# The output projection of the first three token tiles moved into the attention drain, with half-size weight splits and rows normalised ahead of the router in late tiles

## What was changed

- The output projection of row tiles 0 to 2 is made in the drain: 48 steps of three products of 512 columns, one step a turn from turn 4 on, into the banks of the q projection. Their attention output is loaded in the last pair and the drain, split there, and the sums with `h` are stored back to `h`.
- `Wo` and the expert matrix are loaded by column blocks and split in half pieces. 14 of the 18 halves are split in the last pair, 4 in the drain.
- The feed-forward visits tiles 3 to 25 first and 0 to 2 last. The last three visits have no output projection, and there (and for the second tile) the rows of the next tile are normalised ahead of the router.
- The feed-forward weights are copied within HBM in the mixer, then loaded straight into the place of their low part, without the staging ring; the first residual sum comes after the seventh piece instead of the fifth.
- `z` and `wsel` get tiles of their own.

```diff
+ARW = 144
+EARLY = 3
+TILES_OUT = FULL + 1
+LATER = TILES_OUT - EARLY
...
+                if step == 1:
+                    for dst, name in (("base_dram", "base_WT"), ("arw_dram", "ARW")):
+                        sp.dma_start(io[dst], io[name]).then_inc(w2_copied, 16)
...
-    WO_PIECES = KC + 1
-    SPLIT_AT = [1, 2, 3, 4] + [32, 33, 34, 35, 44]
+    WO_PIECES = len(MAIN)
+    WO_RING = 4
+    SPLIT_AT = [GH * (n + 2) + 2 + 3 * h for n in range(7) for h in range(2)] + [GH * SLOTS + 2 * n for n in range(4)]
     LO_AFTER = 2
     def wo_piece(last, slot, i, after=0):
-        turn = GH * slot + i - after
-        return SPLIT_AT.index(turn) if last is None and turn in SPLIT_AT else None
-    def part_of(w, k):
-        return w[:, k * DM:(k + 1) * DM]
+        turn = GH * slot + i - after + (GH * SLOTS if last is None else 0)
+        return SPLIT_AT.index(turn) if last in (True, None) and turn in SPLIT_AT else None
+    OUT_FROM, HALVES = 4, 2 * EARLY
+    A_HI_AT, A_LO_AT = [0, 12, 28], [1, 14, 30]
+    RES_SLOT = [1, 2, 3]
...
+    def out_half(slot, i, after=0):
+        at = GH * slot + i - OUT_FROM - after
+        return (at // KC, at % KC) if 0 <= at < HALVES * KC else (None, None)
...
+            def load_wo(n):
+                if n >= WO_RING:
+                    sp.wait_ge(wo_lo, 2 * (n - WO_RING + 1))
+                if MAIN[n] == "kv":
+                    src = io["BT"].rearrange("p (k m) -> p k m", k=KC)
+                else:
+                    j = MAIN[n][1]
+                    src = io["Wo"].rearrange("(k p) m -> p k m", p=128)[:, :, 128 * j:128 * j + 128]
+                sp.dma_start(wo_stage(n), src).then_inc(wo_loaded[n], 16)
+            def load_at(t, par, done):
+                sp.dma_start(W["at"][:, par], io["att_dram"].rearrange("(k p) t -> p k t", p=128)[:, :, t * 128:(t + 1) * 128]).then_inc(done, 16)
+            def load_res(t):
+                sp.dma_start(ht[:, RES_SLOT[t], :], io["h_dram"][t * 128:(t + 1) * 128, :]).then_inc(res_loaded[t], 16)
+            def store_res(t):
+                sp.wait_ge(half_read, 2 * t + 2)
+                sp.dma_start(io["h_dram"][t * 128:(t + 1) * 128, :], ht[:, RES_SLOT[t], :]).then_inc(res_stored, 16)
...
+                    if last is True and 3 <= slot < 3 + WO_PIECES - WO_RING:
+                        load_wo(slot + WO_RING - 3)
+                    if last is True and slot == 6:
+                        for q in att_stored:
+                            sp.wait_ge(q, 16 * 2 * UNITS // 2)
+                        for t in range(2):
+                            load_at(t, t, ta_loaded[t])
+                    if last is True and slot == 8:
+                        sp.wait_ge(wo_lo, 12)
+                        load_res(0)
                     if last is None and slot == 1:
-                        for k in range(4, 8):
-                            sp.wait_ge(wo_lo, k - 3)
-                            load_wo(k)
-                    if last is None and slot == 2:
-                        for q in att_stored:
-                            sp.wait_ge(q, 16 * UNITS // 2)
-                        for t in range(2):
-                            sp.dma_start(W["at"][:, t], io["att_dram"].rearrange("(k p) t -> p k t", p=128)[:, :, t * 128:(t + 1) * 128]).then_inc(W["a_loaded"][t], 16)
+                        sp.wait_ge(ta_lo, 1)
+                        load_at(2, 0, ta_loaded[2])
+                        sp.wait_ge(wo_lo, 16)
+                        for t in (1, 2):
+                            load_res(t)
+                    if last is None and slot == 3:
+                        store_res(0)
+                        sp.wait_ge(ta_lo, 2)
+                        load_at(EARLY + 1, 1, W["a_loaded"][1])
                     if last is None and slot == 5:
-                        sp.wait_ge(wo_lo, 5)
-                        load_wo(8)
+                        store_res(1)
+                        sp.wait_ge(ta_lo, 3)
+                        load_at(EARLY, 0, W["a_loaded"][0])
...
+            def out_step(half, k):
+                t = half // 2
+                if k == 0:
+                    if half % 2 == 0:
+                        pe.wait_ge(ta_lo, t + 1)
+                    if half < 2:
+                        pe.wait_ge(wo_lo, (10, 2 * WO_PIECES)[half])
+                    if half < BANKS:
+                        pe.wait_ge(main_read, SLOTS * PAIRS - 2 + half)
+                    else:
+                        pe.wait_ge(half_read, half - BANKS + 1)
+                cols = slice(512 * (half % 2), 512 * (half % 2) + 512)
+                for m, (a, b) in enumerate(((0, 0), (0, 1), (1, 0))):
+                    last = nc.tensor.matmul(pr[half % BANKS][:, 0:512], aT[t % 2][a][:, k, :], wq[b][:, k, cols],
+                                            start=(k == 0 and m == 0), stop=(k == KC - 1 and m == 2))
+                if k == KC - 1:
+                    last.then_inc(half_done, 1)
...
+                        if last is None and out_half(slot, i)[0] is not None:
+                            out_step(*out_half(slot, i))
...
+            def a_hi(t):
+                act.wait_ge(ta_loaded[t], 16)
+                if t >= 2:
+                    act.wait_ge(half_done, 2 * (t - 1))
+                nc.scalar.activation(aT[t % 2][0], W["at"][:, t % 2], ACT.Copy).then_inc(ta_hi, 1)
...
-                            act.wait_ge(wo_loaded[k], 16)
-                            nc.scalar.activation(part_of(W["wq_hi"], k), ht[:, k % 4, :], ACT.Copy).then_inc(wo_hi, 1)
+                            act.wait_ge(wo_loaded[k // 2], 16)
+                            nc.scalar.activation(half_of(part_of(W["wq_hi"], k // 2), k % 2), half_of(wo_stage(k // 2), k % 2),
+                                                 ACT.Copy).then_inc(wo_hi, 1)
+                        if last is None and GH * slot + i in A_HI_AT:
+                            a_hi(A_HI_AT.index(GH * slot + i))
...
+            def a_lo(t):
+                dve.wait_ge(ta_hi, t + 1)
+                v.tensor_tensor(aT[t % 2][1], W["at"][:, t % 2], aT[t % 2][0].bitcast(F32), ALU.subtract).then_inc(ta_lo, 1)
+            def add_half(half):
+                t, cols = half // 2, slice(512 * (half % 2), 512 * (half % 2) + 512)
+                dve.wait_ge(half_done, half + 1)
+                dve.wait_ge(res_loaded[t], 16)
+                v.tensor_tensor(ht[:, RES_SLOT[t], cols], pr[half % BANKS][:, 0:512], ht[:, RES_SLOT[t], cols], ALU.add).then_inc(half_read, 1)
...
+                        if last is None and out_half(slot, i, 1)[1] == KC - 1:
+                            add_half(out_half(slot, i, 1)[0])
...
-    RING = 3
-    RESIDUAL_AFTER = 4
-    stage = sb("w2_stage", [128, RING, DM])
+    RESIDUAL_AFTER = 6
+    def raw(k):
+        return w2_part(w_lo, k).bitcast(F32)
...
-    z, wsel = xn[:, 0:ER], xn[:, ER:ER + EXPERTS * ROUTES].rearrange("p (e r) -> p e r", e=EXPERTS)
+    z, wsel = sb("z", [128, ER]), sb("wsel", [128, EXPERTS, ROUTES])
...
+    def attends(u):
+        return not isinstance(u, int) or u < LATER
+    def row0(u):
+        return ((u + EARLY) if attends(u) else (u - LATER)) * 128
...
+            load_res(0, 0, 128)
+            for k in range(PIECES):
+                sp.dma_start(raw(k), srcs[k]).then_inc(w_loaded[k], 16)
+            load_res(1, 1, 128)
...
-                if n1 and not first:
+                ahead = n1 and not first and attends(t + 1)
+                def turns():
+                    if not ahead:
+                        turn_z(t, n)
+                    if n1:
+                        transpose_x(t + 1, n1, 0)
+                if ahead:
                     attn_out(t + 1, 1 - par, n1, between=lambda: turn_z(t, n))
                 wait_count(pe, out_ready, t)
                 three(base_ps[1], n, xT, w2, slice(*CHUNKS[1]), KC, stop=False)
-                if first or not n1:
-                    turn_z(t, n)
-                three(base_ps[2], n, xT, w2, slice(*CHUNKS[2]), KC, stop=False, between_at=TURN_AT,
-                      between=(lambda: transpose_x(t + 1, n1, 0)) if n1 else None)
+                three(base_ps[2], n, xT, w2, slice(*CHUNKS[2]), KC, stop=False, between_at=TURN_AT, between=turns)
...
+                if attends(t):
+                    dve.wait_ge(wo_done, t + 1)
+                    link.done(v.tensor_tensor(h2[0:n, par, 0:512], wo_ps[0][0:n, :], h2[0:n, par, 0:512], ALU.add))
+                    v.tensor_tensor(h2[0:n, par, 512:1024], wo_ps[1][0:n, :], h2[0:n, par, 512:1024], ALU.add).then_inc(wo_read, 1)
+                    dve.wait_ge(wo_read, t + 1)
...
+                fewer = 0 if attends(t) else t + 1 - LATER
+                link = Chain(dve, chain, LINKS * t + (5 + RSQRT_LINKS) - fewer, setup)
+                rows_first = n1 and ((isinstance(t, int) and t == 0) or not attends(t + 1))
+                if rows_first:
+                    residual_ln(t + 1, 1 - par, half_t + par, n1, link)
```

(106 more changed lines are left out.)

## The program it belongs to

```python
h = concatenate([s4d_kernel(x), txt], axis=1)              # (16, 205, 1024)
qkv = layernorm(h) @ Wqkv                                   # 32 q heads of 32, one k, one v
probs = softmax(causal(q @ k.T * d**-0.5 + alibi))
h = h + (probs @ v).reshape(B, S, 1024) @ Wo                # output projection
n = layernorm(h)
logits = n @ router_W.T + router_b                          # 15 routes
p = softmax(logits); p, i = top_k(p, 8)
w = sum over k of p[k] * (expert_map[i[k]] == e)            # 8 experts
lora = ((n @ A.T) * w) @ B * 2.0                            # rank 16 each
h = h + n @ base_W.T + base_b + lora
```

## The kernel as it stood

| what | before |
|---|---|
| median of 3 runs | 1655.49 us (1651.38 to 1656.33) |
| profiled execution, and its span | 1652.73 us, 1650.9 us |
| TensorE busy | 1477.1 us (89%) |
| VectorE, ScalarE, GpSimd busy | 1122.3, 735.3, 436.5 us |
| mean granted TensorE clock | 0.961 |
| last pair: from its slot 1 to slot 1 of the drain | 811.9 to 896.0 us |
| drain: issues of slots 1, 2 and 5 | 896.0, 905.2 and 933.1 us |
| first issue of the feed-forward block | 941.1 us |
| copy of the text rows between two places in HBM | 4928 KB, 25.4 us |
| one split piece 128x1024 | ScalarE 1.06 us, VectorE 1.23 us |
| from tile to tile in the feed-forward | 26.5 us (1199.30 to 1225.79) |

### Its profile

How to read it: one execution, slowest core, us unless ns; L and a number is a source line. 1 busy time by engine, 2 the same in 40 slices (tenths; PEclk the granted TensorE clock), 3 DMA queues, 4 the chain that set the end, 5 groups by cost and what they waited for, 6 DMA issues and landing times. The chain is left out here.

```text
span 1650.9 us, 28882 instructions
## 1 busy us (share of the span) xinstructions
PE 1477.1 (89%) x9700; PEld 1318.4 (80%) x9700; DVE 1122.3 (68%) x4158; ACT 735.3 (45%) x2624; POOL 436.5 (26%) x298
## 2 busy tenths in 40 slices
PE   0356399999999999999999789999999999999999
PEld 0356298887888888888887468999898989999897
DVE  7998378889898989898878664444453544444453
ACT  3456158686868778787878531011101011010100
POOL 0222224453544544444445301011010101001010
PEclk9878699999999999999997699999999999999999
DMA  7245466465454646563646332121212112121210
GB/s 210 51 98 99 93 118 116 73 112 89 78 113 72 121 71 124 83 119 69 126 83 134 99 119 69 47 76 38 76 38 76 51 63 72 42 76 38 77 43 33
DMA packets 110521, 139.81 MB, mean 85 GB/s; under 512 B 13156, under 2 KB 96484, under 8 KB 110040
## 3 DMA queue, kind: packets, MB, share of 16 engines
q1 hardware_dynamic: 110408, 138.41, 37.7%
HBM read 62.82 MB, written 40.30 MB: 62 GB/s over the span
## 5 line engine op out<-in xcount | busy, mean ns | idle before, releaser
L726 ACT ACTIVATE P<-P,nmax 128x128 f32<-128x128 f32 (+1 forms) x1024 | 434.6, 426 | 86.3 <-DVE nmax L814 82.4
L788 POOL TENSOR_TENSOR P<-P,rden 128x512 f32<-128x512 f32 (+1 forms) x256 | 330.2, 1311 | 404.3 <-DVE rden L820 404.0
L814 DVE CUSTOM_DVE_ANT_0 P<-sc,mask 128x128 f32<-128x128 f32 (+1 forms) x1024 | 292.3, 323 | 72.4 <-PE sc L621 67.5
L651 PE MATMUL pr<-xT_hi,wq_hi 128*128 128x410 f32 x576 | 242.7, 421 | 0.5 <-DVE xT_lo L830 0.5
L1152 POOL TENSOR_TENSOR ht<-ht 128x1024 f32<-128x1024 f32 (+1 forms) x26 | 63.0, 2424 | 640.2 <-DVE ht L1179 640.2
L826 DVE COPY PTR<-pt 128x282 f32<-128x282 f32 x512 | 221.0, 432 | 14.4 <-PE pt L631 13.3
L1063 PE MATMUL b<-w_hi,x2T_hi 128*128 128x390 f32 (+3 forms) x624 | 215.8, 346 | 1.0 <-DVE x2T_lo L1189 1.0
L1063 PE MATMUL b<-w_lo,x2T_hi 128*128 128x390 f32 (+3 forms) x624 | 213.2, 342 | 0.0
L1063 PE MATMUL b<-w_hi,x2T_lo 128*128 128x390 f32 (+3 forms) x624 | 212.7, 341 | 0.0
L651 PE MATMUL pr<-xT_lo,wq_hi 128*128 128x410 f32 x576 | 201.3, 350 | 0.0
L651 PE MATMUL pr<-xT_hi,wq_lo 128*128 128x410 f32 x576 | 200.3, 348 | 0.0
(11 more groups left out here) (174 smaller groups left out, 2913.6 us busy)
## 6 DMA issues: line engine op xcount, KB each, us to landing
Qs<-q_hi SPq DMA_DIRECT2D x128, 205.0 KB, 4.8
ht<-h_dram SPq DMA_DIRECT2D x41, 512.0 KB, 3.5
Qs<-q_lo SPq DMA_DIRECT2D x64, 205.0 KB, 5.7
att_dram<-att SPq DMA_DIRECT2D x64, 205.0 KB, 2.9
at<-att_dram SPq DMA_DIRECT2D x25, 512.0 KB, 4.6
out<-ht SPq DMA_DIRECT2D x25, 512.0 KB, 2.6
h_dram<-Y SPq DMA_DIRECT2D x64, 128.0 KB, 3.0
h_dram<-in_txt SPq DMA_DIRECT2D x1, 4928.0 KB, 25.4
```

Of the source, the lines that this page charges most:

```text
L651: last = nc.tensor.matmul(out, w[a][:, i, cols], xT[x][:, i, :], start=(i == 0 and m == 0), stop=(i == KC - 1 and m == 2))
L726: last = nc.scalar.activation(P[rows, j % 2, i, cols], P[rows, j % 2, i, cols], ACT.Exp, scale=-1.0, bias=nmax[at], accum_out=den[at])
L788: lastp = nc.gpsimd.tensor_tensor(w, w, r, ALU.mult)
L814: lastv = v.tensor_tensor_reduce(P[0:n, j % 2, i, cols], sc[i % 2][0:n, cols], mask[0:n, m], 1.0, 3.0e38, ALU.add, ALU.min, nmax[0:n, j % ...
```

## Expected

It took a full TensorE to bound the feed-forward. Its terms, -33.6 (feed-forward) + 17 (drain) + 3 (splits, small waits, copy) - 6 (feed-forward's start), gave about -19.6 us, so 1636 us, range 1622 to 1648.

## Measured

| | before | after |
|---|---|---|
| median | 1654.2 us (9 runs) | 1648.38 us (9 runs, 1645.24 to 1650.82) |
| profiled execution's span | 1650.9 us | 1646.7 us |
| mean granted clock | 0.961 | 0.966 |
| TensorE busy | 1477.1 us | 1467.4 us |

What follows compares the result with a forecast made beforehand.

Steps and rivals of the forecast that it cites:

- The step that failed: Feed-forward: TensorE is full, so each output projection taken out saves a tile's 11.2 us; three tiles, 33.6 us.
- Small waits in the short late tiles: Last feed-forward tiles, without output projection: small waits, sharing 3 us with the last pair's splits and the mixer's copy.
- The drain: Drain: 1.5 us more in each of five slots, 2 in the sixth, 7.7 after attention; 17 us more.
- The reason given for the clock: Drain: TensorE's clock should stay up, at full clock instead of 0.50, because the engine has no holes left.
- The splits: Last pair: moved weight splits meet ScalarE busy 8.69 of 10 us; 3 us, shared with small waits and the copy.
- The copy of the weights within HBM: Mixer: VectorE, not the transfers, sets the pace; cost within the 3 us shared with splits and small waits.
- The feed-forward's start: Start of the feed-forward: two waits shrink or go and first products leave half clock; 6 us less.
- The wait before the second projection: Start of the feed-forward: the wait of 4.98 us before the second output projection should shrink by about 2.
- The wait of 4.03 us for the normalised rows: Start of the feed-forward: this wait should go entirely, within the 6 us less.
- The half clock of the very first products: Start of the feed-forward: the first products should not run at half clock, within the 6 us less.

## Afterwards

### Why the prediction missed

The prediction was 1636 us in a range of 1622 to 1648, from -33.6 us in the feed-forward, +17 in the drain, +3 for splits, copy and small waits, and -6 at the feed-forward's start. The direction was right. The time, 1648.38 us, lies just outside the range, and the gain was 5.8 us and not 19.6.

**The main cause: in each of the three short tiles, in which TensorE no longer makes the next tile's output projection, the rows of the next tile arrive too late.** The change normalises them ahead of the router, but they are loaded only when the tile two before has been stored from the same buffer. VectorE waits 5.95, 6.20 and 5.95 us for that transfer, the router starts late, TensorE stands for 4.14, 4.52 and 4.21 us, and then works at half clock for some 3 to 5 us. With only these loads made earlier, into free buffers, the kernel took 1628.75 us instead of 1648.38, so 19.6 us were lost here. 12.9 us of that are the three holes. The rest is about what the slower clock behind them costs: an estimate from the granted clock (0.50 for 5 us, 0.66 from 1600 to 1605 us, 0.50 for 5 us) gives 6.7 us.

**The step that failed** is the first one: "TensorE is full", therefore "every output projection taken out of it shortens the kernel" by its 11.2 us. The row that it rested on (500.00 of 500 us busy) is an average over tiles that all have the projection. It says that the other chains were hidden, not that they would stay hidden in a tile of 15.2 instead of 26.4 us. "Small waits in the short late tiles" shared 3 us with two other items; they and the slower clock behind them were 19.6. The chain could have been added up from the page before: a store of 512 KB lands in 2.6 us, a load of rows in 3.5, the normalisation takes 4.8 us on VectorE (1200.75 to 1205.56 us there) and the router 3.3 (1214.35 to 1217.66). That is 14.2 us from one tile's last sum to `z`, the result of the router's part on VectorE, which TensorE transposes. In the kernel after it was 14.4 (1563.69 to 1578.11). It does not have the 15.2 us of a whole tile, though: TensorE had only 10.3 us of work between that sum and the transpose of `z`, to 1574.02. Without the two transfers the chain is some 8 us, which fits; with the rows loaded early it took 8.5 us, and no hole was left.

**The order of rows and router** was not weighed at all. With the router put first again in these tiles the kernel took 1651.36 us: VectorE then waited 4.16 us for the transpose of `z` before it normalised, and TensorE stood 5.14, 5.24 and 5.24 us for the normalised rows. The new order is the better one by 3 us, but it needs its rows in time.

**The drain** was forecast at +17 us for 33.6 us of moved products, by the length of a slot with a projection. The products did go where the engine was idle or slow: the granted clock rose from 0.50 to 1.00 in 930 to 940 us, and with 138 of the 144 products taken out again it was 0.50 from 899 to 932 us, the drain was back at 45 us and the kernel at 1639.0 us. The reason given for the clock, that the engine has no holes left, is not enough, though: in that run TensorE counted as busy throughout 910 to 932 us and the clock was still 0.50. The size did not hold either. Of the 17 us (1.5 for each of the first five slots, 2 for the sixth, 7.7 behind them) some 15.5 were meant for the part from the drain's slot 1 on, and that part grew by 10.7 us. The part before it, the last pair and the drain's first slot, was to grow by the other 1.5 us and at most 3 for the splits, and grew by 10.4 us. Together it is 21.1 us against at most 20: two errors nearly cancel, and that is luck.

**The splits** are the term that was short. With the 14 splits of the last pair cut to one column in 128, the drain's slot 1 came 6.3 us sooner and the kernel took 1642.36 us, 6.0 less. The prediction priced them on ScalarE. The waits that TensorE got are for VectorE's copy of the transposed probabilities: 2.8 us in that stretch before, 8.9 us after, and 4.1 us with the splits cut.

**The copy of the weights within HBM** cost nothing: the last pair's slot 1 is issued at 811.55 us, 811.88 before.

**The feed-forward's start** gave 10.6 us and not 6. The wait before the second projection fell from 4.98 to 1.67 us, so by 3.3 and not by 2: VectorE's sum, which had come 3.4 us after the first projection, behind a weight split, now follows it at once. The second projection itself is 1.5 us shorter (12.8 us before, 11.3 after), since the granted clock behind its wait was 0.79 before (962.17 to 970 us) and is 1.00 now (979.5 to 991.8). The wait of 4.03 us for the normalised rows went, as forecast, and with it the slow products behind it (clock 0.68 for 5.35 us, some 1.7 us by that clock). The half clock of the very first products stayed. So the second wait was right and the first 1.3 us short. The forecast named the clock too, but its 6 us were filled by the two waits, and the 3.2 us that the full clock behind them gave back were not in the sum.

Taken together, all stretches but the last gave +10.2 us where +14 was forecast. With the rows loaded early the last stretch gave back 33.9 us, the whole 33.6 that the first step had claimed, and the kernel's 1628.75 us are then 7 us below the forecast.

### What to carry to other kernels

An engine that is busy for 100% of a stretch tells what bounds it now. Before subtracting work from it, add up the longest chain that this work was hiding, with its transfers, and compare it with the work that is left between the chain's start and the place where its result is needed (here 14.4 us against 10.3). When an operation is moved ahead in an in-order queue, ask when its input lands: a wait that was harmless behind other work now delays all that follows, and a buffer shared by a store and the next load makes the load wait for the store. Work put into a stretch with holes at half clock is cheap: 138 products worth 32.2 us at full clock cost 12.4 us here, four tenths. But what must be prepared for it elsewhere, here the splits, has to be priced on each engine that is nearly full there, and VectorE was the one that counted.

### What the runs showed of the hardware

A hole costs TensorE more than its length. In the kernel after, the granted clock was 0.50 for 5 us behind 4.14 us of idle time. From the start of that hole to the start of the next it is 21.9 us (1574.02 to 1595.90), where such a tile takes 15.2 us without holes: 6.7 us for a hole of 4.14. The Trainium skill, "TensorE: Matmul & The Clock Gate", section "What's actually happening", describes a gate that passes half of the pulses after idle time and is released by activity; by that rule the slow stretch behind each hole is to be expected, and the trace agrees.

The share of busy time did not tell the clock. With only 6 of the 144 moved products left in the drain, TensorE counts as busy for 11.00 of 11 us in two windows from 910 to 932 us, at a granted clock of 0.50; with all of them it is busy for as long, at 1.00.

A subtraction on VectorE can take more than twice its time when GpSimd works. The same half split takes 0.68 us or 1.59 us. VectorE's timeline of the kernel after has one of each, and GpSimd's shows what ran beside them:

```profile
831.15 0.68 DVE L997 TENSOR_TENSOR wq_lo<-ht,wq_hi 128x512 fp32r<-128x512 f32 x1
...
868.24 1.59 DVE L997 TENSOR_TENSOR wq_lo<-ht,wq_hi 128x512 fp32r<-128x512 f32 x1
```

```profile
828.71 2.56 POOL L877 TENSOR_TENSOR P<-P,rden 128x512 f32<-128x512 f32 x2 [1.60 <-DVE rden L909]
...
866.72 2.56 POOL L877 TENSOR_TENSOR P<-P,rden 128x512 f32<-128x512 f32 x2 [1.60 <-DVE rden L909]
```

The fast one starts when GpSimd's pair of operations is all but over (831.27). The slow one starts at 868.24 us, inside a pair that ends at about 869.28, and ends 0.55 us after it, as if it had stood until the pair was over. The 14 half splits of the last pair took 15.7 us of VectorE, 1.12 us each; half of a full piece's 1.23 us would be 0.62. The Trainium skill, "SBUF — State Buffer", section "SBUF: two separate sides", says that a GpSimd operation that reads SBUF and a VectorE operation with two inputs in SBUF share a pair of ports under an exclusive lock, and that the later one waits for the whole of the other's instruction. By that rule these splits wait, and the trace agrees. The same thing happens in the short tiles, where a VectorE operation on 15 columns takes 1.04 us (1575.69) beside GpSimd's bias sum and 0.17 us without it (1014.27); there it stands in the chain that TensorE waits for.
